# Attention block of a decoder layer: scores of two heads issued together on the two row halves of TensorE, softmax in half heads, split weights kept in on-chip memory

## The chip, the core and the metric

The kernel runs on one core of one Trainium2 chip. The metric is the device time of one execution in microseconds (us). Three runs of the kernel before took 701.91, 704.8 and 705.0 us, median 704.8 us. The engines are TensorE (PE in the profile, with its weight loads as PEld), VectorE (DVE), ScalarE (ACT), GpSimd (POOL) and SyncE (SP). Each works through its own list in order and waits on semaphores.

## The reference, cut to what matters

Input x is (4, 512, 128): four batches of 512 tokens. The layer has three sub-blocks: self-attention with 16 heads of 64, a small cross-attention (4 heads, 32 keys), and a mixture-of-experts feed-forward (8 experts). The change concerns self-attention alone:

```
qkv = x @ W_attn.T + b_attn                 # 16 heads of 64
att = einsum('bhqd,bhkd->bhqk', q, k) / 8   # causal
FF  = cumsum(shifted relu of head 0's scores)
att = att - FF                              # the same FF for all heads
keep = the 102 smallest FF of each row, and the diagonal
y = softmax(where(keep, att, -inf)) @ v     # then @ W_proj.T + b_proj
```

The later sub-blocks take the result of this one, batch by batch.

## The kernel before, in words

A prologue (about the first 90 us) loads everything, computes the penalty FF for the four batches, folds the value and output projections into one matrix per head, and prunes batch 0 on VectorE. Then a loop of 64 turns runs, one per head (`for g in range(HEADS)`, 16 heads in each of 4 batches). After it comes the feed-forward part to the end.

The 512 query rows of a head are four tiles of 128 rows, t = 0 to 3, and by causality tile t has 128, 256, 384 and 512 keys. One turn g does this, on each engine in the order of its own list:

- TensorE: ten 128x128 transposes of head g's probabilities into banks 3, 4 and 5 (`transpose_probs`, L826); one part of a query/key projection two heads ahead into bank 7 (`project`, three matmuls L771 to L773 of a high/low split product); the scores of head g+2 (`scores`, again L771 to L773: three matmuls for each of the four tiles, on 64 rows, banks 0 to 2); the product with the values into bank 6 (`values`, L805); a group of the value projection into bank 7 (`value_group`, L771 to L773).
- ScalarE: copies the transposes out (`probT_evac`, L626), copies the projection out twice, plain and rounded (`qk_part`, L571), the four exponentials of head g+2 with their row sums (`exps`, L619), copies the value group out (`v_evac`, L630).
- VectorE: in turns with pruning, 8-maximum over four tiles (`pick_best`, L1170), the reciprocal of the row sums of head g+1 (`invert`, L1226), the replacement of those maxima (`mark_best`, L1178), then scores plus penalty with the row minimum for head g+2 (`biased`, L1219, output `neg`). Pruning runs in turns 0 to 11 of batches 0 to 2.
- GpSimd: scales the four probability tiles of head g+1 (`scale_probs`, L387), computes the low part of the projection (`split_qk`, L365), and in every second turn refills the one pair of split weights (`fill_weights`, L370 and L365), since `wh`/`wl` hold only one pair of heads at a time.

A pair of heads lies in one 128-row tile: the even head on rows 0 to 63, the odd head on rows 64 to 127. The kernel before works through one head's half in one turn, and the other half in the next turn. In the last batch (turns 48 to 63) each turn also carries a step of the cross-attention of batch 0 (`side_step`), which uses bank 5 and waits across TensorE and VectorE. `v_evac` in turn g waits for the last matmul of turn g; TensorE's `value_group` waits until both copies of `qk_part` are made, since both use bank 7.

## Time and profile before

| | |
|---|---|
| median of three runs | 704.8 us |
| the profiled execution | 704.11 us |
| its span, first to last instruction | 702.4 us |
| mean granted TensorE clock | 0.976 of full |
| TensorE busy | 661.5 us, 94% |
| VectorE busy | 465.3 us, 66% |
| ScalarE busy | 403.2 us, 57% |
| GpSimd busy | 458.2 us, 65% |

The loop of 64 turns covers about 90 to 550 us of the span. The timeline rows further down give start, length, engine, line and tile of merged instructions; the step from one start to the next on TensorE says what a matmul costs in a stream, because its recorded length also holds its pipeline's depth. Idle time stands in square brackets with what ended it.

### The profile page before, as it was taken

What the parts mean: (1) busy time and instruction counts of PE and PEld (TensorE: products, weight loads), DVE (VectorE), ACT (ScalarE), POOL (GpSimd) and SP (SyncE); (2) the same over time, 40 slices, a digit from 0 to 9 for tenths busy, and PEclk for the clock granted to TensorE, in tenths of its full rate; (3) what the DMA queues carried; (4) which work ended last, traced back from release to release, by engine and by line L of the source; (5) the groups of instructions that cost most, each with busy time, mean ns of one, the idle gap of its engine ahead of it and who ended that gap; (6) DMA issues with size and microseconds to landing.
All of it is one profiled execution on the core that took longest, in us unless ns stands there. A gap on an engine that the chain in (4) does not pass through costs nothing. (4 is left out here: it accounts for less than half of the span.)

```text
span 702.4 us, 11123 instructions
## 1 busy us (share of the span) xinstructions
PE 661.5 (94%) x3284; PEld 481.6 (69%) x3284; DVE 465.3 (66%) x1699; ACT 403.2 (57%) x1024; POOL 458.2 (65%) x515
## 2 busy tenths in 40 slices
PE   3998799999999999999999999899998999999995
PEld 1556576777777777767777777677675677777764
DVE  4799987777487777567878724647463565748462
ACT  1456657777778787777787778656673113131201
POOL 3276389989878889979888988867898021111100
PEclk9999789999999999999999999999998999999999
DMA  9000000000000000000000000000000000000000
GB/s 320 14 1 1 0 2 0 1 1 2 0 1 2 0 1 1 1 0 1 2 1 0 1 1 0 1 2 0 1 1 0 0 2 0 15 1 15 1 16 15
DMA packets 4425, 7.56 MB, mean 11 GB/s; under 512 B 601, under 2 KB 3193, under 8 KB 4114
## 3 DMA queue, kind: packets, MB, share of 16 engines
q1 hardware_dynamic: 4370, 6.90, 2.9%
q8 instruction: 25, 0.41, 0.2%
q14 instruction: 30, 0.25, 0.1%
HBM read 5.85 MB, written 1.05 MB: 10 GB/s over the span
## 5 line engine op out<-in xcount | busy, mean ns | idle before, releaser
L387 POOL TENSOR_SCALAR prob<-prob,inv 128x128 f32<-128x128 f32 x252 | 272.1, 1099 | 51.7 <-DVE inv L1226 51.6
L805 PE MATMUL bank<-probT,VP 128*128 128x512 f32 (+3 forms) x512 | 160.5, 458 | 0.0
L805 PEld LDWEIGHTS bank<-probT,VP 128*128 128x128 f32 x512 | 95.4, 196 | 75.2 <-issue 55.3
L619 ACT ACTIVATE prob<-neg,low 128x128 f32<-128x128 f32 (+3 forms) x256 | 141.4, 575 | 7.1 <-DVE low L1219 6.9
L1219 DVE CUSTOM_DVE_ANT_0 neg<-bank,room 128x128 f32<-128x128 f32 (+3 forms) x128 | 57.7, 489 | 68.0 <-PE bank L773 64.8
L626 ACT COPY probT<-bank 128x512 f32<-128x512 f32 (+1 forms) x192 | 86.5, 525 | 24.5 <-PE bank L826 24.5
L1178 DVE MATCH_REPLACE8 work<-best,work 128x131 f32<-128x131 f32 (+1 forms) x208 | 97.5, 480 | 0.0
L630 ACT COPY VP<-bank 128x512 f32<-128x512 f32 x64 | 37.7, 589 | 98.7 <-PE bank L773 98.4
L771 PE MATMUL bank<-qkh 64*128 64x128 f32 (+3 forms) x256 | 88.8, 347 | 1.8 <-PEq L927 1.8
L1170 DVE MAX8 best<-work 128x8 f32<-128x131 f32 (+1 forms) x208 | 89.1, 484 | 0.7
L1219 DVE CUSTOM_DVE_ANT_0 neg<-bank,bias 128x128 f32<-128x128 f32 (+3 forms) x128 | 57.3, 488 | 48.8 <-PE bank L773 45.9
L365 POOL TENSOR_TENSOR qkl<-qk,qkh 128x512 fp32r<-128x512 f32 x64 | 82.2, 1285 | 9.4 <-ACT qkh L571 8.2
L826 PE MATMUL bank<-ident,prob 128*128 128x128 f32 x640 | 82.0, 275 | 5.7 <-DVE prob L1253 3.5
L826 PEld LDWEIGHTS bank<-ident,prob 128*128 128x128 f32 x640 | 74.5, 142 | 15.0 <-issue 4.2
L772 PE MATMUL bank<-qkl,qkh 64*128 64x128 f32 (+3 forms) x256 | 82.7, 323 | 0.0
L773 PE MATMUL bank<-qkh,qkl 64*128 64x128 f32 (+3 forms) x256 | 82.3, 322 | 0.0
L341 POOL TENSOR_SCALAR rstd<-mv 128x4 f32<-128x4 f32 x16 | 3.7, 234 | 117.3 <-POOLq L340 117.3
L771 PEld LDWEIGHTS bank<-qkh 64*128 64x128 f32 x256 | 48.0, 187 | 24.0 <-issue 24.0
L619 ACT ACTIVATION_READ_ACCUMULATOR prob<-neg,low 128x1 f32 x256 | 53.6, 209 | 0.0
L773 PEld LDWEIGHTS bank<-qkh,qkl 64*128 64x128 f32 x256 | 48.0, 188 | 3.0
L772 PEld LDWEIGHTS bank<-qkl,qkh 64*128 64x128 f32 x256 | 48.1, 188 | 0.0
L771 PE MATMUL bank<-xh,wh 128*128 128x512 f32 x64 | 30.9, 483 | 4.9 <-POOL wl L365 4.9
(193 smaller groups left out, 1122.4 us busy)
## 6 DMA issues: line engine op xcount, KB each, us to landing
w<-in_w SPq DMA_DIRECT2D x1, 2048.0 KB
x<-in_x SPq DMA_DIRECT2D x4, 256.0 KB, 6.1
...
```

The costliest lines, as they stand in the source:

```text
L365: return nc.gpsimd.tensor_tensor(low_, full, high.bitcast(F32), ALU.subtract)
L387: nc.gpsimd.tensor_scalar(tile(prob[s], t), tile(prob[s], t), inv[s][:, t:t + 1], None, ALU.mult)\
L619: last = activation(tile(prob[s], t), tile(neg[s], t), ACT.Exp, scale=-1.0, bias=low[s][:, t:t + 1], accum_out=total[s][:, t:t + 1])
L626: copy(probT[:, i * T:i * T + n], bank[3 + i][:, 0:n]).then_inc(tr_read, 1)
L771: mm(dst, a_[0], b_[0], start=True, stop=False)
L772: mm(dst, a_[0], b_[1], start=False, stop=False)
L773: return mm(dst, a_[1], b_[0], start=False, stop=True)
L805: last = mm(bank[6][:, k * P:T], VP[(g // QUAD) % 2][:, k, c], probT[:, KOFF[k]:KOFF[k] + T - k * P], start=(n == 0 and k == 0), stop=(n = ...
L826: ins = nc.tensor.transpose(bank[3 + at // T][:, at % T:at % T + P], prob[g % 2][:, QOFF[t] + k * P:QOFF[t] + (k + 1) * P], ident[:, :])
L1170: v.max(best[:, t, :], row).then_inc(pick_own[t], 1)
L1178: v.match_replace(row, best[:, t, :], row, MARK).then_inc(pick_own[t], 1)
L1219: v.tensor_tensor_reduce(out=tile(neg[s], t), in0=score_tile(g, t), in1=tile(bias[b % 2], t), scale=1.0, scalar=3.0e38, op0=ALU.add, op1=A ...
```

## The change

`scores` takes a pair of heads p and a step. Step 0 is tile 3, step 1 is tile 2, step 2 is tiles 0 and 1; in each, the matmuls of the two heads alternate, each head into a bank of its own. Steps 0 and 1 of pair p+1 stand in the even turn of pair p, step 2 in the odd one. The transposes are divided in two: eight first, and two (`transpose_rest`) after the first score step, into bank 3 again, so that banks 0, 1, 2 and 5 are free for scores; side steps use bank 4. Exponentials, reciprocals and scalings come by half heads, tiles 3 and 2 and then 0 and 1. The split weights of all eight pairs get a place of their own, over memory that is free by then, and are filled in batch 0 alone. Two additions on GpSimd near the end of the loop are made later.

```diff
...
@@ -29,7 +29,8 @@
 QUAD = 4
 QUADS = H // QUAD
 HEADS = B * H
-AHEAD = 2
+PAIRS_ALL = HEADS // 2
+STEPS = ((3,), (2,), (0, 1))
...
+        homes = [k[:, j] for k in kept for j in range(k.shape[1])]
+        W_HIGH = [wh[:, :, :]] + [home[:, 0] for home in homes]
+        W_LOW = [wl[:, :, :]] + [home[:, 1] for home in homes]
...
@@ -277,14 +291,34 @@
             return 4 + g
 
         VBANKS = [3, 4, 5, 3]
-        SCORE_FIRST = [bank[3][:, 0:W[0]], bank[3][:, W[0]:W[0] + W[1]], bank[4][:, 0:W[2]], bank[5][:, 0:W[3]]]
-
-        def score_tile(g, t):
-
-            return (SCORE_FIRST if g == 1 else SCORE)[t]
+        STEP_BANKS = ((0, 1), (2, 5))
+        FIRST_BANKS = ((0, 1), (2, 5), (3, 4))
+        FIRST_ORDER = ((0, 3), (0, 2), (0, 0), (0, 1), (1, 3), (1, 2), (1, 0), (1, 1))
+        ORDER = ((0, 3), (1, 3), (0, 2), (1, 2), (0, 0), (0, 1), (1, 0), (1, 1))
+        HALVES = ((3, 2), (0, 1))
+        NORM_ORDER = (3, 2, 0, 1)
+
+        def score_tile(p, h, t):
+
+            step = 2 if t < 2 else 3 - t
...
-        SIDE = bank[5]
+        SIDE = bank[4]
 
         def of_fold(buf, q):
...
-            def fill_weights(p):
-                pair = p % PAIRS
+            def fill_weights(pair):
                 pair_w = w_in[:, 0:2 * D].rearrange("p (k d) -> p k d", k=2)[:, :, pair * P:(pair + 1) * P]
-                own(nc.gpsimd.tensor_copy(wh[:, :, :], pair_w))
-                split_low(wl[:, :, :], pair_w, wh[:, :, :]).then_inc(w_ready, 1)
+                own(nc.gpsimd.tensor_copy(W_HIGH[pair], pair_w))
+                split_low(W_LOW[pair], pair_w, W_HIGH[pair]).then_inc(w_ready, 1)
...
-            def scale_probs(g):
-
-                s = g % 2
-                pool.wait_ge(inv_ready, g)
-                for t in range(NT):
-                    nc.gpsimd.tensor_scalar(tile(prob[s], t), tile(prob[s], t), inv[s][:, t:t + 1], None, ALU.mult)\
-                        .then_inc(norm_ready, 1)
+            def scale_probs(p, h):
+
+                for half, tiles_ in enumerate(HALVES):
+                    pool.wait_ge(inv_ready, halves(p, h, half))
+                    for t in tiles_:
+                        nc.gpsimd.tensor_scalar(tile(prob[h], t), tile(prob[h], t), inv[h][:, t:t + 1], None, ALU.mult)\
+                            .then_inc(norm_ready, 1)
...
-                    if g % 2 and part_of(g) + 1 < PARTS:
+                    if g % 2 and (part_of(g) + 1) // 2 < PAIRS:
...
                 if g == LAST + 10:
                     power(1, LN_EPS)
                 if g == LAST + 11:
-                    add_bias_after_norm(1)
                     power(2, LN_EPS)
                 if g == LAST + 12:
-                    add_bias_after_norm(2)
                     split_hn()
+                if g == LAST + 13:
                     vblk_copy(1)
-                    add_beta(0)
+                if g == LAST + 14:
+                    add_bias_after_norm(1)
+            add_bias_after_norm(2)
+            add_beta(0)
...
-            def exps(g):
-                s = g % 2
-                for t in range(NT):
-                    act.wait_ge(neg_ready, NT * g + t + 1)
-                    last = activation(tile(prob[s], t), tile(neg[s], t), ACT.Exp, scale=-1.0, bias=low[s][:, t:t + 1],
-                                      accum_out=total[s][:, t:t + 1])
-                last.then_inc(exp_done, 1)
+            def exps(p, h, tiles_):
+
+                for t in tiles_:
+                    act.wait_ge(neg_ready, negs(p, h, t))
+                    ins = activation(tile(prob[h], t), tile(neg[h], t), ACT.Exp, scale=-1.0, bias=low[h][:, t:t + 1],
+                                     accum_out=total[h][:, t:t + 1])
+                    if t in (2, 1):
+                        ins.then_inc(exp_done, 1)
 
             def probT_evac(g):
-                for m, (i, n) in enumerate(((0, T), (2, T // 2), (1, T))):
+                for m, (i, n) in enumerate(((0, T), (1, T), (2, T // 2))):
                     act.wait_ge(tr_mm, 3 * g + m + 1)
-                    copy(probT[:, i * T:i * T + n], bank[3 + i][:, 0:n]).then_inc(tr_read, 1)
+                    copy(probT[:, i * T:i * T + n], bank[4 if i == 1 else 3][:, 0:n]).then_inc(tr_read, 1)
...
-            exps(0)
-            exps(1)
+            exps(0, 0, HALVES[0])
+            exps(0, 0, HALVES[1])
+            exps(0, 1, HALVES[0])
...
+                p, ahead = g // 2, g // 2 + 1 < PAIRS_ALL
+                if g % 2 == 0:
+                    exps(p, 1, HALVES[1])
                 probT_evac(g)
+                if ahead:
+                    exps(p + 1, 0, HALVES[1] if g % 2 else (3,))
                 if part_of(g) < PARTS:
                     qk_part(part_of(g))
                 if g == LAST + 6:
                     xs_exps()
-                if g + AHEAD < HEADS:
-                    exps(g + AHEAD)
+                if ahead and g % 2 == 0:
+                    exps(p + 1, 0, (2,))
+                if ahead and g % 2:
+                    exps(p + 1, 1, HALVES[0])
                 if group_of(g) < GROUPS:
...
-                if part == 0:
+                if part == 0 and p < PAIRS:
...
-                split_mm(bank[7][:, :], (wh[:, part, :], wl[:, part, :]), (xh[i][:, :], xl[i][:, :])).then_inc(qk_mm, 1)
-
-            def scores(g):
-                i, half = (g // 2) % 2, g % 2
-                s = slice(half * HD, (half + 1) * HD)
-                pe.wait_ge(qk_ready, 2 * (g // 2) + 2)
-                if g > 1:
-                    pe.wait_ge(neg_ready, NT * g)
-                for t in range(NT):
-                    ins = split_mm(score_tile(g, t), (qkh[i][s, 0, tok(t)], qkl[i][s, 0, tok(t)]),
-                                   (qkh[i][s, 1, 0:W[t]], qkl[i][s, 1, 0:W[t]]))
-                    if t:
-                        ins.then_inc(score_mm, 1)
+                pair = p % PAIRS
+                split_mm(bank[7][:, :], (W_HIGH[pair][:, part, :], W_LOW[pair][:, part, :]), (xh[i][:, :], xl[i][:, :]))\
+                    .then_inc(qk_mm, 1)
+
+            def scores(p, step):
+
+                i = p % 2
+                if step == 0:
+                    pe.wait_ge(qk_ready, 2 * p + 2)
+                if p == 1 and step < 2:
+                    pe.wait_ge(neg_ready, 2 * NT)
+                elif p:
+                    pe.wait_ge(neg_ready, 2 * NT * p + (-4, 0, 2)[step])
+                for t in STEPS[step]:
+                    for n, (q_, k_) in enumerate(((qkh, qkh), (qkh, qkl), (qkl, qkh))):
+                        for h in range(2):
+                            s = slice(h * HD, (h + 1) * HD)
+                            ins = mm(score_tile(p, h, t), q_[i][s, 0, tok(t)], k_[i][s, 1, 0:W[t]], start=(n == 0),
+                                     stop=(n == 2))
+                ins.then_inc(score_mm, 1)
...
-                for m, k in enumerate((0, 2, 1, 3)):
-                    if m < 3:
+                for m, k in ((0, 0), (1, 1), (1, 3), (2, 2)):
+                    if k != 3:
                         pe.wait_ge(tr_read, 3 * g + m + 1)
                     last = mm(bank[6][:, k * P:T], VP[(g // QUAD) % 2][:, k, c],
                               probT[:, KOFF[k]:KOFF[k] + T - k * P], start=(n == 0 and k == 0),
-                              stop=(n == H - 1 and k == 3))
+                              stop=(n == H - 1 and k == 2))
...
-                for t in range(NT):
-                    pe.wait_ge(norm_ready, NT * g + t + 1)
-                    if t == 2 and side_done(g):
-                        pe.wait_ge(side_read, side_done(g))
-                    for k in range(t + 1):
-                        at = KOFF[k] + (t - k) * P
-                        ins = nc.tensor.transpose(bank[3 + at // T][:, at % T:at % T + P],
-                                                  prob[g % 2][:, QOFF[t] + k * P:QOFF[t] + (k + 1) * P], ident[:, :])
-                        if t == NT - 1 and k != 1:
-                            ins.then_inc(tr_mm, 1)
+                for t in NORM_ORDER:
+                    pe.wait_ge(norm_ready, norms(g, t))
+                    last = transposed(g, bank[3], 0, (t,))
+                last.then_inc(tr_mm, 1)
+                if side_done(g):
+                    pe.wait_ge(side_read, side_done(g))
+                transposed(g, bank[4], 1, (3, 2, 1))
+                transposed(g, bank[4], 3, (3,)).then_inc(tr_mm, 1)
+
+            def transpose_rest(g):
+                pe.wait_ge(tr_read, 3 * g + 1)
+                transposed(g, bank[3], 2, (3, 2)).then_inc(tr_mm, 1)
...
             for g in range(HEADS):
                 b, n = divmod(g, H)
+                p, ahead = g // 2, g // 2 + 1 < PAIRS_ALL
                 transpose_probs(g)
+                if ahead:
+                    scores(p + 1, 2 if g % 2 else 0)
+                transpose_rest(g)
+                if n == 0 and b:
+                    attention_rows(b - 1)
+                if ahead and g % 2 == 0:
+                    scores(p + 1, 1)
                 if part_of(g) < PARTS:
                     if g:
                         pe.wait_ge(v_read, group_of(g))
                     project(part_of(g))
-                if n == 0 and b:
-                    attention_rows(b - 1)
-                if g + AHEAD < HEADS:
-                    scores(g + AHEAD)
                 if g >= LAST and n in SIDE_TURNS:
...
-            SCORES_IN = [1, 1, 2, 3]
-
-            def biased(g):
-                s, b = g % 2, g // H
-                for t in range(NT):
-                    if t != 1:
-                        dve.wait_ge(score_mm, 3 * g + SCORES_IN[t])
-                    v.tensor_tensor_reduce(out=tile(neg[s], t), in0=score_tile(g, t), in1=tile(bias[b % 2], t), scale=1.0,
-                                           scalar=3.0e38, op0=ALU.add, op1=ALU.min,
-                                           accum_out=low[s][:, t:t + 1]).then_inc(neg_ready, 1)
-
-            def invert(g):
-
-                dve.wait_ge(exp_done, g + 1)
-                v.reciprocal(inv[g % 2][:, :], total[g % 2][:, :]).then_inc(inv_ready, 1)
+            def biased(p, tiles_):
+                b = 2 * p // H
+                for h, t in tiles_:
+                    dve.wait_ge(score_mm, 3 * p + (3 if t < 2 else 4 - t))
+                    v.tensor_tensor_reduce(out=tile(neg[h], t), in0=score_tile(p, h, t), in1=tile(bias[b % 2], t),
+                                           scale=1.0, scalar=3.0e38, op0=ALU.add, op1=ALU.min,
+                                           accum_out=low[h][:, t:t + 1]).then_inc(neg_ready, 1)
+
+            def invert(p, h, half):
+
+                dve.wait_ge(exp_done, halves(p, h, half))
+                two = slice(0, 2) if half else slice(2, 4)
+                v.reciprocal(inv[h][:, two], total[h][:, two]).then_inc(inv_ready, 1)
...
-            biased(0)
-            biased(1)
-            dve.wait_ge(exp_done, 1)
-            own(v.reciprocal(inv[0][:, :], total[0][:, :]))
-            for t in range(NT):
+            biased(0, FIRST_ORDER[0:6])
+            invert(0, 0, 0)
+            invert(0, 0, 1)
+            dve.wait_ge(inv_ready, 2)
+            for t in NORM_ORDER:
                 v.tensor_scalar(tile(prob[0], t), tile(prob[0], t), inv[0][:, t:t + 1], None, ALU.mult)\
                     .then_inc(norm_ready, 1)
+            biased(0, FIRST_ORDER[6:8])
+            invert(0, 1, 0)
 
...
                 pruning = b + 1 < B and n < ROUNDS - 1
+                if g % 2 == 0:
+                    invert(p, 1, 1)
                 if pruning:
                     pick_best()
-                if g + 1 < HEADS:
-                    invert(g + 1)
+                if n == 0 and b:
+                    attention_add(b - 1)
+                if ahead:
+                    biased(p + 1, ORDER[4:8] if g % 2 else ORDER[0:4])
+                if ahead and g % 2:
+                    invert(p + 1, 0, 1)
                 if pruning:
                     mark_best()
-                if n == 0 and b:
-                    attention_add(b - 1)
                 if n == ROUNDS - 1 and b + 1 < B:
                     prune_wait()
                     own(mark_dropped())
                     own(add_ff(b + 1, lambda t: tile(bias[(b + 1) % 2], t)))
-                if g + AHEAD < HEADS:
-                    biased(g + AHEAD)
                 if n == ROUNDS + 1 and b + 2 < B:
                     fill_work(b + 2)
                     pick_best(again=False)
                     mark_best()
                 if g >= LAST:
                     side_step(n)
-                    if 0 <= n - 1 < E:
-                        split_w1(n - 1)
+                if ahead:
+                    invert(p + 1, g % 2, 0)
+                if g >= LAST and 0 <= n - 1 < E:
+                    split_w1(n - 1)
             attention_add(B - 1)
             dve.wait_ge(acc_free, B)
             def result_moments():
```

TensorE, one turn of before: the end of the projection, the scores of one head, the start of the values. In all rows of an order a 64-row score matmul is written as 128 rows.

```order
L773 MATMUL bank7<-xh1,wl 128x512
L771 MATMUL bank0<-qkh1 128x128
L772 MATMUL bank0<-qkl1,qkh1 128x128
L773 MATMUL bank0<-qkh1,qkl1 128x128
L771 MATMUL bank0<-qkh1 128x256
L772 MATMUL bank0<-qkl1,qkh1 128x256
L773 MATMUL bank0<-qkh1,qkl1 128x256
L771 MATMUL bank1<-qkh1 128x384
```

TensorE, an even turn of the changed kernel: eight transposes (L872), step 0 of the next pair, the two transposes left, the start of step 1.

```order
L872 MATMUL bank3<-ident,prob0 128x128 x4
L872 MATMUL bank4<-ident,prob0 128x128 x4
L843 MATMUL bank2<-qkh1 128x512
L843 MATMUL bank5<-qkh1 128x512
L843 MATMUL bank2<-qkl1,qkh1 128x512
L843 MATMUL bank5<-qkl1,qkh1 128x512
L843 MATMUL bank2<-qkh1,qkl1 128x512
L843 MATMUL bank5<-qkh1,qkl1 128x512
L872 MATMUL bank3<-ident,prob0 128x128 x2
L843 MATMUL bank0<-qkh1 128x384
L843 MATMUL bank1<-qkh1 128x384
```

The scores now stand right behind the transposes, ahead of the projection, with both heads' banks in turn, and the two last transposes stand between two steps.

ScalarE, one turn of before, beginning with the copy of the value group of the turn ahead of it.

```order
L630 COPY VP0<-bank7 128x512
L626 COPY probT<-bank3 128x512
L626 COPY probT<-bank5 128x256
L626 COPY probT<-bank4 128x512
L571 ACTIVATE qk<-bank7,bq_neg 128x512
L571 ACTIVATE qkh1<-bank7,bq_neg 128x512
L619 ACTIVATE prob0,total0<-neg0,low0 128x128
L619 ACTIVATE prob0,total0<-neg0,low0 128x256
L619 ACTIVATE prob0,total0<-neg0,low0 128x384
L619 ACTIVATE prob0,total0<-neg0,low0 128x512
```

ScalarE, an even turn of the changed kernel, from the same copy (L666) to its like.

```order
L666 COPY VP0<-bank7 128x512
L654 ACTIVATE prob1,total1<-neg1,low1 128x128
L654 ACTIVATE prob1,total1<-neg1,low1 128x256
L662 COPY probT<-bank3 128x512
L662 COPY probT<-bank4 128x512
L662 COPY probT<-bank3 128x256
L654 ACTIVATE prob0,total0<-neg0,low0 128x512
L606 ACTIVATE qk<-bank7,bq_neg 128x512
L606 ACTIVATE qkh1<-bank7,bq_neg 128x512
L654 ACTIVATE prob0,total0<-neg0,low0 128x384
L666 COPY VP0<-bank7 128x512
```

Two exponentials of the odd head now stand ahead of the copies of the transposes, and one of the next even head stands between the copies and `qk_part`.

## Rows read from the trace of the kernel before

**Rows 1.** The page, busy time, share of the span and instructions

```profile
PE 661.5 (94%) x3284; PEld 481.6 (69%) x3284; DVE 465.3 (66%) x1699; ACT 403.2 (57%) x1024; POOL 458.2 (65%) x515
```

**Rows 2.** Windows: stretch, length, busy (count) by engine, PEclk, DMA share, GB/s

```profile
250.00:350.00 100.00, 98.58 (x514) 73.33 (x513) 71.13 (x284) 74.98 (x198) 87.09 (x86) 1.00 0.00 1
450.00:550.00 100.00, 91.87 (x460) 66.70 (x460) 53.26 (x197) 57.63 (x154) 76.03 (x75) 0.93 0.00 1
```

**Rows 3.** Timeline of TensorE over one turn: start, length, engine, line, tile

```profile
268.72 2.42 PE L805 MATMUL bank<-probT,VP 128*128 128x512 f32 x8
270.90 0.48 PE L771 MATMUL bank<-vph,xh 128*128 128x512 f32 x1
...
271.68 1.25 PE L826 MATMUL bank<-ident,prob 128*128 128x128 f32 x10
...
272.69 0.48 PE L771 MATMUL bank<-xh,wh 128*128 128x512 f32 x1
...
273.55 0.32 PE L771 MATMUL bank<-qkh 64*128 64x128 f32 x1
...
273.71 0.27 PE L772 MATMUL bank<-qkl,qkh 64*128 64x128 f32 x1
...
273.83 0.27 PE L773 MATMUL bank<-qkh,qkl 64*128 64x128 f32 x1
...
275.10 0.39 PE L772 MATMUL bank<-qkl,qkh 64*128 64x512 f32 x1
...
275.34 0.39 PE L773 MATMUL bank<-qkh,qkl 64*128 64x512 f32 x1
...
275.66 1.13 PE L805 MATMUL bank<-probT,VP 128*128 128x512 f32 x2
```

**Rows 4.** Timeline of ScalarE, same turn and the end of the exponentials before

```profile
269.79 0.74 ACT L619 ACTIVATE prob<-neg,low 128x512 f32<-128x512 f32 x1
...
271.88 0.59 ACT L630 COPY VP<-bank 128x512 f32<-128x512 f32 x1 [1.26 <-PE bank L773]
...
272.64 1.35 ACT L626 COPY probT<-bank 128x512 f32<-128x512 f32 x3 [0.17 <-PE bank L826]
...
273.86 0.71 ACT L571 ACTIVATE qk<-bank,bq_neg 128x512 f32<-128x512 f32 x1
...
274.45 0.70 ACT L571 ACTIVATE qkh<-bank,bq_neg 128x512 fp32r<-128x512 f32 x1
...
275.01 0.43 ACT L619 ACTIVATE prob<-neg,low 128x128 f32<-128x128 f32 x1
...
275.40 0.53 ACT L619 ACTIVATE prob<-neg,low 128x256 f32<-128x256 f32 x1
...
275.89 0.63 ACT L619 ACTIVATE prob<-neg,low 128x384 f32<-128x384 f32 x1
```

**Rows 5.** Timeline of VectorE in the same turns

```profile
268.83 0.69 DVE L1219 CUSTOM_DVE_ANT_0 neg<-bank,room 128x512 f32<-128x512 f32 x1
...
269.44 1.69 DVE L1170 MAX8 best<-work 128x8 f32<-128x131 f32 x4
...
271.04 0.17 DVE L1226 RECIPROCAL inv<-total 128x4 f32<-128x4 f32 x1
...
274.54 0.29 DVE L1219 CUSTOM_DVE_ANT_0 neg<-bank,room 128x128 f32<-128x128 f32 x1 [1.50 <-PE bank L773]
```

**Rows 6.** Timeline of GpSimd in the same turns

```profile
268.60 1.28 POOL L365 TENSOR_TENSOR qkl<-qk,qkh 128x512 fp32r<-128x512 f32 x1
...
269.84 0.39 POOL L370 CAST wh<-w_in 128x256 fp32r<-128x256 f32 x1
...
270.41 0.74 POOL L365 TENSOR_TENSOR wl<-w_in,wh 128x256 fp32r<-128x256 f32 x1 [0.18 <-POOLq L335]
...
272.37 4.28 POOL L387 TENSOR_SCALAR prob<-prob,inv 128x128 f32<-128x128 f32 x4
```

**Rows 7.** Timeline of TensorE at the start of batch 1 (turn 16)

```profile
202.93 0.47 PE L771 MATMUL bank<-xh,wh 128*128 128x512 f32 x1 [1.42 <-POOL wl L365]
```

38 lines of the change are left out of this document (32 added, 6 removed).

## The prediction, made before the changed kernel was run

> **What bounds the kernel now.** I read the busy times first: TensorE is busy for 94% of the span, no other engine for more than 66% [rows 1]. Then the windows: in a stretch of ordinary turns TensorE is busy 98.58 of 100 us at full granted clock, while GpSimd has 87.09, ScalarE 74.98 and VectorE 71.13; in the last batch it falls to 91.87 at a mean clock of 0.93 [rows 2]. Then one turn on TensorE from start to start [rows 3]: values 268.72 to 270.90 = 2.18 us, value group to 271.68 = 0.78, ten transposes to 272.69 = 1.01, projection to 273.55 = 0.86, scores to 275.66 = 2.11. Together 6.94 us, and the reader should see no hole in it. ScalarE waits 1.26 us for TensorE [rows 4], VectorE 1.50 us [rows 5]. So an ordinary turn is bound by TensorE, a pair of turns costs 13.88 us, and what it saves counts until another chain closes.
>
> **Scores, step by step.** A score matmul of 128 columns follows the one before after 0.12 us, one of 512 after 0.24 [rows 3]. The step for 384 columns I take between, at 0.17, and for 256 at 0.12. One head is then 3 x (0.12 + 0.12 + 0.17 + 0.24) = 1.95. Leaving the 64 rows costs 0.08 (275.34 to 275.66 is 0.32 instead of 0.24) [rows 3]; I take the same for entering.
> No stretch of before has the two halves in turn, so their price has two ends. Low: a pair of matmuls costs what one does; steps 0, 1 and 2 take 0.72, 0.52 and 0.72 us for both heads. High: they follow each other, 1.44, 1.04 and 1.44. Between lies a third: the streams overlap, but each weight load still needs its 0.11 to 0.12 of the 128-column row; then the steps take 0.72, 0.70 and 1.40. I take the low end, because in rows 3 the price follows the columns streamed above 256, so a second stream on idle rows should be free.
> The Trainium skill (TensorE: Matmul & The Clock Gate, Part 3: Packing small matmuls — row/col tiling) says that matmuls on different row groups run together, about 4 ns apart; the sum goes the same way by it. Against the change stands a sentence of TensorEngine Tiling (Array Packing), Tiling Modes, Key Properties, in the same skill: "Changing tiling mode (not just tile) drains the TensorE". The 0.08 us at the end of a head's scores is what that drain shows here [rows 3].
> Three steps per pair need six mode changes instead of four: +0.16 us per pair.
>
> **TensorE alone, per pair of turns.** Even turn: eight transposes 0.81, step 0 0.72 + 0.17, two transposes 0.20, step 1 0.52 + 0.17, projection 0.78, values 2.18, value group 0.78 = 6.33. Odd turn: 0.81 + 0.89 + 0.20 + 0.78 + 2.18 + 0.78 = 5.64. Sum 11.97 against 13.88.
>
> **What comes late instead.** Two new orders close a chain that TensorE's saving does not shorten. First, in an even turn ScalarE has two exponentials of the odd head between the copy of the value group and the copies of the transposes, and TensorE's two remaining transposes need bank 3 copied. Durations from rows 4: value copy 0.59, tile 0 0.39 (275.01 to 275.40), tile 1 0.49, tile 2 about 0.60, tile 3 about 0.71, three transposes' copies 1.35 (the first 0.59), both projection copies 0.59 + 0.70 = 1.29. The value copy starts 0.20 after TensorE's next transposes (271.88 against 271.68) [rows 3, 4]. Bank 3 is free 0.59 + 0.88 + 0.59 + 0.1 = 2.16 us after it starts, 2.36 into the turn, where TensorE is ready at 0.81 + 0.89 = 1.70: it waits 0.66. Everything behind it in TensorE's list (step 1, projection, values, value group) moves too.
> Second, in pruning turns, `invert` of the odd head's small tiles stands ahead of `pick_best` on VectorE, and the new `neg` is behind both. Chain from the even turn's value copy to the odd turn's: 0.59 + 0.88, handover 0.2, reciprocal 0.17, 8-maximum 1.69, neg of tile 3 0.69 [rows 5], handover 0.2, exponential of tile 3 0.71, projection copies 1.29, handover 0.1, value group and its copy 0.98 (270.90 to 271.88) [rows 3, 4] = 7.50. Without pruning the first chain rules: 2.16 + 0.20 + 0.69 + 0.78 + 2.18 + 0.98 = 6.99. The handovers are estimates from the 0.20 above.
> Odd turn, value copy to value copy: 0.59, then the copies, whose third waits for the rest of the transposes (0.81 + 0.89 + 0.20 into the turn, then handover) and ends at about 2.3; exponentials of tiles 0 and 1, 0.88, to 3.2; projection copies to 4.5; tiles 3 and 2, 1.31, to 5.8. The value group would be ready a little earlier, so ScalarE sets it: 5.8.
> A pruning pair is 7.50 + 5.8 = 13.3 against 13.88: -0.58. A plain pair is 6.99 + 5.8 = 12.8: -1.08.
> GpSimd keeps 4.28 + 1.28 = 5.56 per turn and loses the fill of 0.39 + 0.74, about 1.2 with its wait, in each second turn from batch 1 on [rows 6]. It stays under 6.65 per turn, so the removed fill is worth nothing in ordinary turns. In batch 0 the fill stays, 6.7 per odd turn and 5.6 per even one, still under 13.3.
>
> **Sum.** Batches 0 to 2 have 18 pruning pairs, 18 x -0.58 = -10.4, and 6 plain ones, -6.5. Starts of batches 1 and 2: the 1.42 us that TensorE waited for the refilled weights [rows 7] go, but the 0.59 copy of the attention result now lies in ScalarE's chain: twice -0.8. Once per batch, three times, a rounding copy of about 0.6 falls into the same chain: +1.8. These two cancel. Last batch: six full pairs at -1.08, of which I count half, -3.2, since its side steps wait across engines as before [rows 2]. The prologue waits for pruning on VectorE, and the feed-forward is not changed: 0, within 1 us either way. The later additions on GpSimd: 0, hidden by TensorE; were they late, the next normalisation would wait one addition, 1.28 by the like-sized row [rows 6]. Total -20, of the profiled execution's 704.1: 684. The median of the runs shown is 0.7 above it: 685 us.
>
> **Rivals.** (a) The loads do not overlap: halves share streams, but each load keeps its slot. Step 2 costs 0.68 more and lies in the odd turn's chain (transposes left, neg of tiles 0 and 1, exponentials): a pruning pair 14.0, a plain one 13.5. 18 x +0.1 - 6 x 0.4 - 1 = -2, 702 us, no change. For it: the 128-column rows are all one length, so something other than columns limits them [rows 3]. Against: a load for other rows need not queue.
> (b) TensorE stays the bound. The handovers are shorter than drawn, or ScalarE's copies start earlier: 11.97 to 12.5 per pair, 24 x -1.4 to -1.9, last batch -5: 654 to 665. For it: ScalarE's bare work per pair is 2 x (0.59 + 1.35 + 1.29 + 2.19) = 10.8 and VectorE's about as much, both under 12. Against: both lists are in order and each wait above is a real one.
> (c) Slower: the halves do not run side by side. Place: steps 1 and 2. Price: step 2 +0.72 in the odd chain, step 1 +0.52 in TensorE's part of the even one, where the value group then starts about 0.1 later than its bank allows. A pair is 14.1 to 14.2, 24 x +0.25, last batch +1.5: 712 us. It decides once the odd turn's chain passes 13.88 - 7.50 = 6.38, so once step 2 costs over 1.3 us. For it: no row shows two halves together. Against: it asks that half the array idle with work queued for it.
>
> **How the numbers follow.** Forecast (675 to 697): 0.45. (b), with what lies up to 675: 0.20. (a), 697 to 706: 0.20. (c), above 706: 0.15. Half a per cent, 3.5 us, is about what can be told from no change. All of the first two and a tenth of the whole from (a) are faster: 0.75. The rest of (a) and a little of (c) are the same: 0.12. Slower: 0.13. The range leaves out the far ends of (b) and (c): 660 to 709. The forecast's own is 675 to 697.
>
> **What would show it.** Turns should alternate, long even (7.5) and short odd (5.8). In an even turn TensorE should wait about 0.7 us for ScalarE's copy before the two transposes left. Two matmuls of different heads should start within 0.05 us of each other, step 0 taking 0.7 to 0.8 us; 1.4 would be (c), and step 2 at 1.4 with step 0 at 0.7 would be (a). VectorE's `pick_best` in even turns should start only after the exponential of tile 1. Turns 16 and 32 should lose the wait for GpSimd's weights. The prediction is wrong if TensorE is still gapless, or if GpSimd's scaling is what the transposes wait for.

## The result, and the profile after

Four runs of the changed kernel gave 669.75 us (median, 669.02 to 670.26), against 703.83 us for the kernel before (median of four): a ratio of 0.9518, 95% interval 0.9491 to 0.9544. The change makes the kernel 4.8% faster. The forecast was 685 us. The direction and the mechanism were right. The gain was larger than forecast, 34 us instead of 20, and lies just below the forecast's own range of 675 to 697, though inside the stated range of 660 to 709. It falls into rival (b) by its size, but not by that rival's mechanism: (b) wanted TensorE without holes and at most 12.5 us per pair of turns, and the pair takes 12.68 with waits in it.

The head of the page after, which answers to [rows 1]:

```profile
span 668.1 us, 11050 instructions
## 1 busy us (share of the span) xinstructions
PE 613.0 (92%) x3284; PEld 427.4 (64%) x3284; DVE 477.3 (71%) x1763; ACT 403.5 (60%) x1024; POOL 432.7 (65%) x467
```

TensorE still has 3284 matmuls, but is busy 48 us less, because matmuls of two heads now lie on top of each other. VectorE has 64 instructions more (the reciprocals by halves) and GpSimd 48 fewer (the refills). The windows after, which answer to [rows 2]; columns are the stretch, its length, busy time and count of PE, PEld, DVE, ACT and POOL, and the granted clock:

```profile
250.00:350.00 100.00, 95.89 (x548) 66.85 (x547) 79.49 (x322) 80.19 (x212) 83.34 (x76) 0.98 0.00 1
430.00:515.00 85.00, 80.43 (x443) 55.22 (x442) 51.93 (x195) 55.47 (x148) 70.43 (x65) 0.95 0.00 1
```

In 100 us TensorE now does 548 matmuls instead of 514, and is idle for 4.1 us instead of 1.4. The holes are small, but no other engine is full either: in the even turns the bound is now a chain that goes through several engines in turn. ScalarE's copies of the value groups mark the turns:

```profile
239.44 0.59 ACT L666 COPY VP<-bank 128x512 f32<-128x512 f32 x1 [0.46 <-PE bank L817]
245.18 0.58 ACT L666 COPY VP<-bank 128x512 f32<-128x512 f32 x1
252.13 0.59 ACT L666 COPY VP<-bank 128x512 f32<-128x512 f32 x1 [0.46 <-PE bank L817]
257.86 0.57 ACT L666 COPY VP<-bank 128x512 f32<-128x512 f32 x1
```

The even turn takes 252.13 - 245.18 = 6.95 us, the odd one 5.73. A pair costs 12.68 instead of 13.87. One even turn on TensorE, answering to [rows 3]:

```profile
244.93 1.04 PE L872 MATMUL bank<-ident,prob 128*128 128x128 f32 x8
245.92 0.50 PE L843 MATMUL bank<-qkh 64*128 64x512 f32 x2
246.26 0.40 PE L843 MATMUL bank<-qkl,qkh 64*128 64x512 f32 x2
246.50 0.39 PE L843 MATMUL bank<-qkh,qkl 64*128 64x512 f32 x2
247.16 0.44 PE L872 MATMUL bank<-ident,prob 128*128 128x128 f32 x2 [0.27 <-ACT probT L662]
...
251.13 0.50 PE L815 MATMUL bank<-vph,xh 128*128 128x512 f32 x1
...
252.90 0.33 PE L843 MATMUL bank<-qkh 64*128 64x128 f32 x2
...
253.57 0.28 PE L843 MATMUL bank<-qkh,qkl 64*128 64x256 f32 x2
...
253.78 0.44 PE L872 MATMUL bank<-ident,prob 128*128 128x128 f32 x2
```

"x2" in one row is the thing to see: both heads' matmuls of 512 columns start together, and the next two follow 0.34 and 0.24 us later. The 0.24 is the step of one head in [rows 3], and the 0.34 behind the change from 128 rows to 64 is that of one head alone in experiment 2 (316.08 to 316.42). Step 2, twelve small matmuls, takes 253.78 - 252.90 = 0.88 us for both heads. The two transposes left wait for ScalarE's copy of bank 3, as predicted, but only for about 0.34 us (246.50 to 247.16 is 0.66, where the step out of the 64 rows alone is 0.32), half of the 0.66 of the prediction. The chain through ScalarE and VectorE in the same turn, answering to [rows 4, 5], first ScalarE:

```profile
245.18 0.58 ACT L666 COPY VP<-bank 128x512 f32<-128x512 f32 x1
245.64 0.41 ACT L654 ACTIVATE prob<-neg,low 128x128 f32<-128x128 f32 x1
246.03 0.51 ACT L654 ACTIVATE prob<-neg,low 128x256 f32<-128x256 f32 x1
246.53 1.48 ACT L662 COPY probT<-bank 128x512 f32<-128x512 f32 x3
249.11 0.72 ACT L654 ACTIVATE prob<-neg,low 128x512 f32<-128x512 f32 x1 [1.10 <-DVE low L1282]
249.83 0.67 ACT L606 ACTIVATE qk<-bank,bq_neg 128x512 f32<-128x512 f32 x1
250.40 0.68 ACT L606 ACTIVATE qkh<-bank,bq_neg 128x512 fp32r<-128x512 f32 x1
```

and VectorE:

```profile
246.67 0.17 DVE L1290 RECIPROCAL inv<-total 128x2 f32<-128x2 f32 x1 [1.19 <-ACT prob L654]
246.79 1.69 DVE L1236 MAX8 best<-work 128x8 f32<-128x131 f32 x4
248.39 0.67 DVE L1282 CUSTOM_DVE_ANT_0 neg<-bank,room 128x512 f32<-128x512 f32 x1
```

Read from top to bottom by start times, this is the second chain of the prediction, link by link: the value copy (245.18), the odd head's exponentials, the reciprocal that waits 1.19 us for them, the 8-maximum, `neg`, ScalarE's exponential that waits 1.10 us for it, the two projection copies, and TensorE's value group (251.13) behind them.

Where the 34.3 us of the span went, from the value copies of the profiled executions (copy of turn 0; turns 1 to 16, 17 to 32, 33 to 48, 49 to 59; the rest to the end):

```
                turn 0   1-16    17-32   33-48   49-59   rest
before           95.4   114.1    113.0   111.4    88.3   180.2
after            92.1   109.4    106.4   103.3    78.6   178.3
before_kept      92.4   114.1    111.5   111.5    85.5   178.8
both             91.7   109.1    103.7   100.7    77.3   177.3
spread           94.6   105.7    100.6    99.8    77.3   177.4
merged           92.0   110.0     99.3    99.1    74.7   184.4
best             91.0   105.6     99.4    99.1    76.4   182.4
```

The lower rows are experiments, named below. For the change: -3.3 ahead of turn 0, -4.7, -6.6, -8.1 and -9.7 in the loop, -1.9 behind it.

### The profile page after: what moved, and what is told of

Same layout as the page of the kernel before. It is cut to its first block and busy times, and to the rows that moved or that the text cites. A ratio compares the mean times of both kernels' runs of the same rounds, so it can differ in the third digit from the quotient of the medians.

```text
span 668.1 us, 11050 instructions
## 1 busy us (share of the span) xinstructions
PE 613.0 (92%) x3284; PEld 427.4 (64%) x3284; DVE 477.3 (71%) x1763; ACT 403.5 (60%) x1024; POOL 432.7 (65%) x467
## 5 line engine op out<-in xcount | busy, mean ns | idle before, releaser
L420 POOL TENSOR_SCALAR prob<-prob,inv 128x512 f32<-128x512 f32 x252 | 272.1, 1096 | 35.1 <-DVE inv L1290 34.7
L654 ACT ACTIVATE prob<-neg,low 128x512 f32<-128x512 f32 (+3 forms) x256 | 142.1, 559 | 30.5 <-DVE low L1282 30.3
L872 PE MATMUL bank<-ident,prob 128*128 128x128 f32 x640 | 100.0, 284 | 18.9 <-ACT probT L662 6.1
L872 PEld LDWEIGHTS bank<-ident,prob 128*128 128x128 f32 x640 | 74.0, 143 | 49.0 <-ACT probT L662 17.5
L1282 DVE CUSTOM_DVE_ANT_0 neg<-bank,room 128x512 f32<-128x512 f32 (+3 forms) x128 | 55.3, 485 | 14.2 <-PE bank L843 13.0
L1282 DVE CUSTOM_DVE_ANT_0 neg<-bank,bias 128x512 f32<-128x512 f32 (+3 forms) x128 | 54.8, 484 | 4.4 <-PE bank L843 4.2
L843 PE MATMUL bank<-qkh 64*128 64x512 f32 (+3 forms) x256 | 52.0, 402 | 5.2 <-POOL qkl L399 3.4
L666 ACT COPY VP<-bank 128x512 f32<-128x512 f32 x64 | 37.2, 582 | 30.4 <-PE bank L817 30.3
L843 PE MATMUL bank<-qkl,qkh 64*128 64x512 f32 (+3 forms) x256 | 42.0, 324 | 0.0
L843 PE MATMUL bank<-qkh,qkl 64*128 64x512 f32 (+3 forms) x256 | 41.8, 322 | 0.0
L815 PE MATMUL bank<-vph,xh 128*128 128x512 f32 x64 | 35.7, 557 | 4.8 <-ACT qkh L606 3.5
L843 PEld LDWEIGHTS bank<-qkh 64*128 64x128 f32 x256 | 24.4, 186 | 23.3 <-issue 13.9
L1129 PE MATMUL bank<-qkl,w1h 128*128 128x512 f32 x80 | 34.9, 436 | 0.0
```

The lines of the kernel that those rows point to most:

```text
L420: nc.gpsimd.tensor_scalar(tile(prob[h], t), tile(prob[h], t), inv[h][:, t:t + 1], None, ALU.mult)\
L654: ins = activation(tile(prob[h], t), tile(neg[h], t), ACT.Exp, scale=-1.0, bias=low[h][:, t:t + 1], accum_out=total[h][:, t:t + 1])
L666: copy(VP[(j // NT) % 2][:, j % NT, :], bank[bank_][:, :]).then_inc(v_read, 1)
L815: mm(dst, a_[0], b_[0], start=True, stop=False)
L843: ins = mm(score_tile(p, h, t), q_[i][s, 0, tok(t)], k_[i][s, 1, 0:W[t]], start=(n == 0), stop=(n == 2))
L872: ins = nc.tensor.transpose(to[:, at + (t - k) * P:at + (t - k + 1) * P], prob[g % 2][:, QOFF[t] + k * P:QOFF[t] + (k + 1) * P], ident[:, :])
```

## The experiments

Each was timed beside the kernel before, on the same chip; ratios are to that, with 95% intervals.

**1. Do the halves run together because they alternate?** The order within a step is changed: all three matmuls of the even head, then all three of the odd one.

```diff
-                    for n, (q_, k_) in enumerate(((qkh, qkh), (qkh, qkl), (qkl, qkh))):
-                        for h in range(2):
+                    for h in range(2):
+                        for n, (q_, k_) in enumerate(((qkh, qkh), (qkh, qkl), (qkl, qkh))):
```

> The changed kernel with one edit: in each score step the three matmuls of the even head stand ahead of the three of the odd head, instead of in turn. Theory (the gain is that two matmuls on the two row halves run at the price of one): steps 0, 1 and 2 go from 0.72, 0.52 and 0.7 us to about 1.4, 1.0 and 1.4. Step 0 lies beside the wait for the copy of bank 3, steps 1 and 2 in the chains, so a pair of turns goes from 12.68 to 13.4 to 13.9 us, 30 pairs by 0.7 to 1.2 make 21 to 36 us: 691 to 706 us. Rival (the order of steps, half softmax and kept weights carry the gain, and the alternation adds little): a pair stays under 13.0, 670 to 678 us.

670.40 us, 0.9504 [0.9449, 0.9560]: the same as the change itself. That is the range of the expectation's rival, but not its reason, as experiment 2 shows: the two halves still run together. TensorE's timeline in it:

```profile
248.23 0.51 PE L843 MATMUL bank<-qkh 64*128 64x512 f32 x2
248.56 0.40 PE L843 MATMUL bank<-qkl,qkh 64*128 64x512 f32 x2
248.80 0.40 PE L843 MATMUL bank<-qkh,qkl 64*128 64x512 f32 x2
```

The rows still read "x2". The single records behind the first row start at 248.226 and 248.236, and the next at 248.564. A record does not name its head, but each head has only one matmul of this form (`qkh` on both sides) in the step: so the odd head's first matmul, fourth in the list, starts 10 ns after the even head's first, and 0.33 us ahead of the even head's second. In the changed kernel the two are 3 ns apart. So here each row half works off its own matmuls, and whether they alternate in the list made no difference that could be told. On the changed kernel's 3 ns: the Trainium skill (TensorE: Matmul & The Clock Gate, Part 3: Packing small matmuls — row/col tiling) gives about 4 ns between matmuls of different row groups, and the trace agrees. The same part says that matmuls start strictly in the order of the list; in this experiment's trace they do not, and the measurement decides.

**2. What would it cost if they did not run together?** Between the heads of each tile, and between tiles 0 and 1, a full-row matmul of 8 columns is put, whose output is overwritten; it cuts the two halves apart, at five places per pair.

```diff
+                    for h in range(2):
+                        if h or t == 1:
+                            mm(score_tile(p, h, t)[:, 0:8], ident[:, :], ident[:, 0:8], start=True, stop=True)
+                        for n, (q_, k_) in enumerate(((qkh, qkh), (qkh, qkl), (qkl, qkh))):
```

> The changed kernel, but the two heads' halves can't meet: for each tile the even head's three matmuls, then one full-row matmul of 8 columns into the odd head's bank, then the odd head's three; another such matmul between tiles 0 and 1, five per pair. Theory (each row half works off its own matmuls, whatever their order in the list, so that only something on all rows keeps them apart): steps double, +0.72, +0.52 and +0.7 us, plus five cuts of 0.2 to 0.3 us each; a pair goes from 12.68 to about 14.5 to 15.5 us, 725 to 755 us. Rival (matmuls of the two halves never ran together and their starts in the profile are only recorded so): the steps keep their length, and only the cuts cost, 690 to 705 us as in the run with the cuts alone.

846.49 us, 1.2088 [1.2001, 1.2175]: slower than any theory gave. Step 2 in it:

```profile
308.26 0.32 PE L845 MATMUL bank<-qkh 64*128 64x128 f32 x1
308.42 0.27 PE L845 MATMUL bank<-qkl,qkh 64*128 64x128 f32 x1
308.53 0.27 PE L845 MATMUL bank<-qkh,qkl 64*128 64x128 f32 x1
308.73 0.39 PE L842 MATMUL bank<-ident 128*128 128x8 f32 x2
309.05 0.32 PE L845 MATMUL bank<-qkh 64*128 64x128 f32 x1
...
311.05 0.27 PE L845 MATMUL bank<-qkh,qkl 64*128 64x256 f32 x1
```

Now every row is "x1". The step takes 3.00 us instead of 0.88. Each of the three cuts is 0.32 from its start to the next (308.73 to 309.05), and makes the steps around it dearer too: 308.53 to 308.73 is 0.20, where a matmul of this size otherwise takes 0.11. The same matmuls one after another without cuts are therefore less than 3.00 - 0.96 = 2.04; an estimate from the kernel before, where tiles 0 and 1 of one head take 0.79 (273.55 to 274.35 in its trace), is twice that and 0.09 to leave the 64 rows, 1.7 us. A cut then costs about 0.44. The odd turn is 335.18 - 327.33 = 7.85 us instead of 5.73, longer by just the 2.12 of this step. The granted clock comes on top, in these windows of one turn each:

```profile
157.55:165.40 7.85, 7.85 (x45) 6.10 (x44) 3.27 (x17) 5.17 (x14) 3.46 (x5) 1.00 0.01 2
165.40:174.22 8.82, 8.82 (x42) 5.98 (x40) 6.93 (x26) 5.47 (x17) 7.53 (x9) 1.00 0.00 0
...
307.50:315.30 7.80, 7.80 (x45) 6.06 (x44) 3.27 (x17) 5.12 (x14) 3.22 (x4) 1.00 0.00 0
315.30:327.30 12.00, 12.00 (x42) 7.86 (x41) 7.89 (x27) 5.50 (x16) 8.35 (x8) 0.72 0.00 1
```

Turns 7 and 8 are both at full clock, and this pair takes 16.67 us, 3.99 more than in the changed kernel. The last two rows are an odd turn at full clock and then an even turn of 12.0 us with a mean granted clock of 0.72, though TensorE is recorded as busy for all of both. What remains: a rival, "the halves only look simultaneous in the records", wanted 690 to 705 us, and even the fastest run of this kernel, 841.30 us, is 171 us above the change. About 30 pairs at 3.99 are an estimate of 120 of them, and the other 50 go mostly with the clock. How much is the lost overlap is not read off exactly, since the cuts are in it. By the steps of one head in the kernel before it is an estimate of 0.8 us for step 2 (1.7 - 0.88), 0.7 for step 0 and 0.5 for step 1, 2.0 per pair, and five cuts at 0.44 are 2.2. No run has the cuts alone, with the heads' matmuls otherwise as in the changed kernel, so this split is not shown. It is near what the fastest pairs of experiment 6 save, 12.09 us against 13.87 before, 1.78 less with as many changes between 64 and 128 rows.

**3. What are the kept weights worth?** Once with everything else of the change but the old refill, once in the kernel before alone.

```diff
-        W_HIGH = [wh[:, :, :]] + [home[:, 0] for home in homes]
-        W_LOW = [wl[:, :, :]] + [home[:, 1] for home in homes]
+        W_HIGH = [wh[:, :, :]] * PAIRS
+        W_LOW = [wl[:, :, :]] * PAIRS
...
-                    if g % 2 and (part_of(g) + 1) // 2 < PAIRS:
+                    if g % 2 and part_of(g) + 1 < PARTS:
```

> The changed kernel with one pair of split weights refilled for every pair in all batches, as before, instead of eight kept. Theory (the removed fill is worth nothing in ordinary turns, only the wait for the weights at the starts of batches goes): GpSimd has 2 x 5.56 + 1.2 = 12.3 us per pair, still under 12.68, so 0 to +4 us, 670 to 674 us, with a wait for the weights at three or four places. Rival (with the shorter turn GpSimd is on the path, since its fill stands ahead of the scaling that the next transposes wait for): +0.3 us or more per pair, 24 pairs, 677 us or more.

669.78 us, 0.9507 [0.9460, 0.9554]: with the rest of the change, the kept weights are worth nothing on balance. In the profiled executions the balance has two sides: with the refill turn 51 is 1.95 us longer (12.26), but turns 15 and 31 take 6.02 and 6.03 instead of 7.37 us each. Why the kept weights cost that much there was not looked into.

The kernel before, with the kept weights alone:

```diff
+        homes = [k[:, j] for k in kept for j in range(k.shape[1])]
+        W_HIGH = [wh[:, :, :]] + [home[:, 0] for home in homes]
...
-                if part == 0:
+                if part == 0 and p < PAIRS:
```

> The kernel before with the kept split weights alone. Theory: its ordinary turns stay at 6.93 us, since TensorE has no hole in them; it loses the waits of 1.42 us at turns 16 and 32 and of 1.49 us at turn 56: 4 to 5 us, about 699 to 700 us. Rival (GpSimd's load is felt elsewhere too): 10 us or more faster, 694 us or less.

696.60 us, 0.9902 [0.9875, 0.9928]: there they are worth about 1%. Turn 16 falls from 9.03 to 7.38 us, turn 32 from 9.04 to 7.38, turn 51 from 12.94 to 11.82 and turn 56 from 9.54 to 7.80; turn 2 is 1.75 longer in this execution, 8.90 instead of 7.15. By the table the loop gains 4.3 us; the other 4.4 of the spans' 8.7 us lie ahead of turn 0 and behind turn 59, and the former is the variation of experiment 7. In the changed kernel with the refill, turn 16 takes 8.37 us and without it 8.36: another wait stands there (experiment 5), so the removed one shows nothing. Parts of a change do not add up.

**4. Which chain binds the even turn?** The prediction had named two. The experiment breaks either, alone and together. On ScalarE, the odd head's two exponentials go behind the first copy of the transposes; on VectorE, `pick_best` goes ahead of the reciprocal.

```diff
                 for m, (i, n) in enumerate(((0, T), (1, T), (2, T // 2))):
+                    if m == 1 and g % 2 == 0:
+                        exps(g // 2, 1, HALVES[1])
...
-                if g % 2 == 0:
-                    exps(p, 1, HALVES[1])
...
-                if g % 2 == 0:
-                    invert(p, 1, 1)
                 if pruning:
                     pick_best()
+                if g % 2 == 0:
+                    invert(p, 1, 1)
```

Both edits:

> The changed kernel with two moves in even turns: on ScalarE the first copy of the transposes stands ahead of the two exponentials of the odd head; on VectorE the 8-maximum stands ahead of the reciprocal that waits for these exponentials. Theory (the even turn's 6.95 us is the chain value copy, exponentials, copy of bank 3, and in pruning turns reciprocal, 8-maximum, neg, exponential, projection copies): bank 3 is free about 0.9 us earlier, the neg of tile 3 about 1 us earlier, an even turn falls to 6.2 to 6.5 and a pair to 12.0 to 12.3: 30 pairs by 0.4 to 0.6, 652 to 660 us. Rival (the even turn is set by TensorE's own work or by GpSimd): within 2 us of the changed kernel, 668 to 672 us.

662.29 us, 0.9411 [0.9364, 0.9458]. ScalarE alone:

> The changed kernel with only ScalarE's move: in even turns the first copy of the transposes ahead of the two exponentials. Theory (two chains of nearly one length set the even turn, 6.95 us: over bank 3, and in pruning turns over reciprocal, 8-maximum, neg and the projection copies): plain even turns fall to 6.6, but in pruning turns the exponentials end 0.4 to 0.6 us later and the second chain grows by as much: 18 x +0.45 - 10 x 0.35 = +4 to +5 us, 672 to 677 us. Rival (the bank's chain alone rules): all even turns 6.6, 660 us.

673.12 us, 0.9553 [0.9526, 0.9580]. VectorE alone:

> The changed kernel with only VectorE's move: the 8-maximum ahead of the reciprocal in even turns. Theory: the second chain gets shorter, the one over bank 3 is untouched and already 6.95 us: 0 to 1 us, 668.5 to 670 us, while both moves together gave 662.3. Rival (VectorE's chain alone rules): 660 to 663 us.

669.13 us, 0.9513 [0.9473, 0.9553]. The even pruning turns are 6.95 us in the change, 7.44 with the ScalarE edit alone, 6.93 with the VectorE edit alone, 6.59 with both. In turns 28 and 44, which have no pruning, the ScalarE edit alone is enough for 6.59 instead of 6.93. So in the pruning turns two chains of equal length end at the value group. There the ScalarE edit lengthens the one through VectorE (the reciprocal, with `pick_best` behind it, is now later by a copy) and so loses; the VectorE edit leaves the one through bank 3, so wins nothing; only together they win, and by 7.5 us. The value copies with both edits:

```profile
243.50 0.58 ACT L668 COPY VP<-bank 128x512 f32<-128x512 f32 x1
250.10 0.59 ACT L668 COPY VP<-bank 128x512 f32<-128x512 f32 x1 [1.00 <-PE bank L817]
255.83 0.58 ACT L668 COPY VP<-bank 128x512 f32<-128x512 f32 x1
```

ScalarE now waits 1.00 us for TensorE's value group ahead of the copy that ends the even turn. I had expected down to 652: TensorE's own even turn is 6.33 by the prediction's sum, and the turn came to 6.59.

**5. The irregular turns.** In turn 12 of a batch VectorE also builds the penalty of the next batch, and in turn 14 of batches 0 and 1 it starts the pruning of the batch after that. In the changed kernel, before GpSimd's scaling of turn 15:

```profile
189.59 4.26 POOL L420 TENSOR_SCALAR prob<-prob,inv 128x512 f32<-128x512 f32 x4 [4.13 <-DVE inv L1290]
```

GpSimd stands idle 4.13 us for a reciprocal that takes 0.15 us, because that work is ahead of it in VectorE's list. Turns 13 to 16 take 6.02, 7.92, 7.36 and 8.36 us instead of 5.73 and 6.95. The edit, on top of experiment 4's, spreads the extra work over turns 12 to 15 and puts the penalty sums of turn 12 behind the reciprocal.

```diff
-                    own(add_ff(b + 1, lambda t: tile(bias[(b + 1) % 2], t)))
-                if n == ROUNDS + 1 and b + 2 < B:
+                if n == ROUNDS and b + 2 < B:
                     fill_work(b + 2)
+                if n == ROUNDS + 1 and b + 2 < B:
                     pick_best(again=False)
+                if n == ROUNDS + 2 and b + 2 < B:
                     mark_best()
...
+                if n == ROUNDS - 1 and b + 1 < B:
+                    own(add_ff(b + 1, lambda t: tile(bias[(b + 1) % 2], t)))
```

> The version with the first copy ahead of the two exponentials and the 8-maximum ahead of the reciprocal, and with VectorE's work around turn 12 to 14 of a batch spread: the reciprocal for tiles 3 and 2 ahead of the penalty sums in turn 12; filling in turn 13, first maximum in 14, first replacement in 15, instead of all in 14. Theory (turns 14 to 16 take 7.9, 7.4 and 8.4 us because GpSimd's scaling waits for a reciprocal that stands behind this work, and GpSimd's low part of the projection behind that): turns 13 to 15 come down by 1 to 3 us in each of two batches and 1 us in the third, 656 to 660 us against 662.3. Rival (these turns are long for another reason, the change of batch): within 1 us of 662.3.

656.07 us, 0.9322 [0.9280, 0.9363]. Turns 13 to 16 are 6.52, 7.10, 5.74 and 7.02. In its windows TensorE is full again:

```profile
250.00:350.00 100.00, 98.83 (x578) 70.00 (x576) 83.01 (x335) 85.22 (x226) 90.56 (x81) 1.00 0.00 1
```

578 matmuls in 100 us, against 514 before and 548 after the change, about as full as in the kernel before.

**6. Can the even turn reach TensorE's own time?** Steps 0 and 1 go together behind the projection and the transposes left, so that neither GpSimd's low part nor bank 3 is waited for; ScalarE's projection copies go ahead of the exponential of tile 3.

```diff
+                if g % 2 == 0:
+                    transpose_rest(g)
...
+                if ahead and g % 2 == 0:
+                    scores(p + 1, 0)
+                    scores(p + 1, 1)
...
-                if ahead:
-                    exps(p + 1, 0, HALVES[1] if g % 2 else (3,))
+                if ahead and g % 2:
+                    exps(p + 1, 0, HALVES[1])
...
+                if ahead and g % 2 == 0:
+                    exps(p + 1, 0, (3,))
```

> As the version spread over turns 12 to 15, and with a new order in even turns: on TensorE transposes, projection, the two transposes left, then steps 0 and 1 in one piece; on ScalarE the projection copies ahead of the exponential of tile 3. Theory (an even turn is then set by TensorE: 0.26 us that step 0 waits for GpSimd's low part and two mode changes of 0.08 go): even turns 6.59 to 6.2 us, 30 pairs by 0.3 to 0.4: 9 to 12 us less than that version, about 646 to 650 us. Rival (ScalarE or VectorE close the pair at once, since their bare work is 10.9 and 11.2 us): less than 4 us.

657.40 us, 0.9338 [0.9285, 0.9391]: not the 646 to 650 that I had expected. The ordinary even turns did fall to 6.32 us, but from batch 1 on only; in batch 0, where GpSimd still fills the weights, turns 1 to 16 take 110.0 us instead of 105.7. So I kept that order for batches 1 to 3 alone:

```diff
+                late = g % 2 == 0 and b > 0
+                if ahead and not late:
+                    scores(p + 1, 2 if g % 2 else 0)
...
+                if ahead and late:
                     scores(p + 1, 0)
                     scores(p + 1, 1)
```

> The merged order of even turns only from batch 1 on, the spread version's order in batch 0, where GpSimd still fills weights (merged, its pairs took 7.8 + 5.8 us there, spread 6.6 + 5.7). Theory (pairs of 12.09 instead of 12.32 us in batches 1 to 3, and no loss in batch 0): 656.1 less 4 to 6, 650 to 653 us. Rival (the merged order's gain in ordinary pairs is given back at the changes of batch): within 1.5 us of 656.1.

655.43 us, 0.9316 [0.9282, 0.9351], the lowest of the study, but not to be told from experiment 5's 656.07. The table shows where the gain went: against experiment 5 turns 17 to 32 gain 1.2 us, 33 to 48 0.7 and 49 to 59 0.9, and the rest behind turn 59 loses 5.0. There the granted clock fell. Windows of 4 us in this kernel:

```profile
486.00:490.00 4.00, 2.02 (x14) 1.52 (x14) 1.25 (x7) 2.33 (x7) 2.51 (x2) 0.92 0.01 2
490.00:494.00 4.00, 4.00 (x13) 2.13 (x12) 0.69 (x2) 0.00 (x0) 4.00 (x5) 0.66 0.00 0
494.00:498.00 4.00, 3.62 (x21) 2.43 (x20) 0.70 (x2) 1.45 (x3) 1.44 (x2) 1.00 0.00 0
498.00:502.00 4.00, 3.51 (x17) 1.62 (x16) 1.81 (x3) 1.17 (x2) 0.00 (x0) 1.00 0.01 2
502.00:506.00 4.00, 4.00 (x16) 2.96 (x16) 2.97 (x6) 0.63 (x1) 0.00 (x0) 0.62 0.00 0
```

and in experiment 5's kernel, around the same work:

```profile
490.00:494.00 4.00, 1.42 (x10) 0.91 (x9) 1.84 (x10) 2.32 (x7) 2.48 (x4) 1.00 0.01 2
494.00:498.00 4.00, 4.00 (x24) 2.83 (x23) 0.69 (x2) 0.24 (x1) 4.00 (x5) 1.00 0.00 0
```

TensorE was idle for about half of one window in both, 1.98 us in the one and 2.58 in the other. Behind it the one had a mean granted clock of 0.66 and the other kept the full 2.4 GHz. These are single profiled executions, so this tells where the 5 us are in them, not that the order of the steps caused it.

**7. The moved additions.** They go back to their old turns, with the rest of the change kept.

```diff
                 if g == LAST + 11:
+                    add_bias_after_norm(1)
                     power(2, LN_EPS)
                 if g == LAST + 12:
+                    add_bias_after_norm(2)
```

> The changed kernel with the additions and the copy on GpSimd near the end of the loop at their old turns. Theory (they are hidden there, as predicted at 0): 669 to 671 us. Rival (part of the last batch's 9.7 us came from moving them away from the scaling that transposes wait for): 672 to 676 us.

672.36 us, 0.9547 [0.9526, 0.9568]. By its time this is the rival's range. But turns 49 to 59 take 78.65 us, against 78.63 in the change, so inside the loop the additions are hidden in either place. Of its profiled span's 3.1 us, 1.7 lie ahead of turn 0 and 1.3 behind turn 59. Behind turn 59 kernels whose code is the same there differ by as much, 178.33 us in the change and 179.32 in experiment 3's refill, so whether the additions cost anything there is not told. Ahead of turn 0 the kernels differ without any edit: the first 8-maximum starts at 25.52 us before, 23.44 after and 26.20 in this one, and over ten other profiled executions between 22.91 and 26.11. In the kernel before, eight score matmuls at 16.21 take 4.60 us, in the change 2.39, at a recorded granted clock of 1.00 in both. All thirteen traces follow this: where the eight take 2.39 to 2.61 us (six of them), the 8-maximum starts by 23.8 us, and where they take 4.60 (seven), from 25.5 us on. That start is worth two to three us either way and belongs to no edit; why the eight differ stays open.

## Why the prediction came out as it did

- **TensorE is the bound of an ordinary turn before the change.** Right. It gave up 48.5 us of busy time, and 34 of them reached the end.
- **The price of two halves.** The low end was right: 3 ns between the heads, and no step costs more than one head's. For step 2, 0.72 + 0.17 = 0.89 was worked out. The 0.88 from its first start to the next transpose leaves out the entry: the last transpose ahead of it is followed after 0.20 us instead of 0.11. With that it is 0.98, 0.09 more than the sum. Experiment 1 shows that it does not even need the alternation; experiment 2, that the streams are truly side by side. Rivals (a) and (c), which both needed a dearer step 2, fall with it. Entering and leaving the 64 rows come to 0.09 each.
- **What comes late instead.** Right in mechanism: long even and short odd turns, two chains, the wait of the two transposes left, GpSimd not the bound in ordinary turns. The wait of the two transposes was sized at 0.66 and is about 0.34. The odd turn was 5.8, set by ScalarE, and is 5.73; ScalarE has no gap from its third copy of the transposes to the value copy, but TensorE has no wait in it either: its own odd turn is 239.25 to 244.93 = 5.68 us, against the 5.64 of the sum, so the two lie 0.05 apart.
- **The size of the even chain.** This term was mis-sized: 7.50 us was predicted for a pruning turn and 6.95 measured. Its links against the prediction's: value copy to exponential 0.46 instead of 0.59 (the next instruction starts ahead of the recorded end), handover and reciprocal 0.26 instead of 0.37, 8-maximum to `neg` 1.60 instead of 1.69, `neg` to exponential 0.72 instead of 0.89, projection copies with handover 1.30 instead of 1.39, together 0.59 less; the rest agrees to 0.04. I had entered the value copy, the 8-maximum and `neg` with their recorded lengths, and handovers on top, where the step from start to start is what a link costs; [rows 4] already showed the difference (273.86 to 274.45 is 0.59 at a recorded length of 0.71). A pruning pair saves 1.19 us, twice the predicted 0.58.
- **Two chains, not one.** I had the pruning turn bound by the second and the plain one by the first (7.50 and 6.99). The plain one is right, as experiment 4's 6.59 in turns 28 and 44 shows. In the pruning turn both chains come to the same 6.93 to 6.95. A plain pair saves 1.21, predicted 1.08.
- **Batches 0 to 2.** Predicted -16.7, measured -19.4. With 24 pairs at 1.2 it would be -28.7. The irregular turns give 9 us back, and this was missed: I had priced the attention result and the rounding copy there, and not VectorE's building of the next penalty in front of a reciprocal that GpSimd waits for. Two errors of opposite sign. Experiment 5 takes most of the second back. About 2 of the 9 us lie elsewhere: turns 2 to 5 of batch 0 take 28.50 us, where 28.82 stood before. There GpSimd has an addition of 1.28 us per turn besides the scaling and the fill, which the prediction had left out (5.56 + 1.28 + 1.2 = 8.0 us in turns 1 and 3), and the transposes do wait for its scaling:

```profile
105.89 0.77 PE L872 MATMUL bank<-ident,prob 128*128 128x128 f32 x5 [0.55 <-POOL prob L420]
```

  Experiment 5 leaves these turns as they are (7.22, 6.57, 8.16 and 6.57 us).
- **The kept weights.** The 1.42 us of turn 16 [rows 7] do go, and I had them cancelled by other copies; experiment 3 agrees in the total, 0 with the rest of the change. In the kernel before they would have been worth about 1%, a part of it in turn 56, whose like wait I had not listed.
- **The last batch.** Predicted -3.2, measured -9.7. Counting its pairs by half had no row behind it. The odd turns kept their full gain (6.57 to 6.58 beside side steps, where 7.83 stood before), turn 51 gained 2.6 and turn 56 1.7. Over turn 51 TensorE was idle for 2.9 us before, with a mean granted clock of 0.74 (447.76 to 460.70 us), and for 2.1 us at 0.83 after (423.75 to 434.06 us).
- **Outside the loop.** Predicted 0, measured -3.3 ahead and -1.9 behind. Of the first, 2.1 us stand ahead of the first 8-maximum, which is the variation of experiment 7; the other 1.2 are not explained. The second is not more than what executions with the same code there differ by (176.92 us in experiment 4's VectorE kernel, 179.32 with the refill). So of the 34 us of these two executions, the 29 in the loop are the change's.

By terms: 2.7 too little in batches 0 to 2, 6.5 in the last batch, 5.2 outside the loop. Together 14.4, which but for rounding is the difference of the forecast's 20 from the measured 34.3.
